# Fourteen middle passes of a pipelined transformer kernel: unrolled by Python, or run as a loop on each engine

## The chip, the cores and the metric

The kernel runs on one core of a Trainium2 chip. The metric is the device time of one execution, in microseconds. The kernel before takes 5123.8 us (median of 3 runs, 5122.44 to 5125.08).

## The reference

A batch of 16 items goes through one early-fusion transformer layer with 128 channels. Each item has 1024 image positions and 77 text positions, 1101 rows in all:

```python
h = tok(x, W)                                  # 29 features -> 128, plus position table
h = concatenate([h, txt(x_txt, tables, W)])    # 77 text rows from table lookups
h = h + attn(layernorm(h))                     # 8 heads of 64, full softmax over 1101 keys
h = h + ffn(layernorm(h))                      # shared SwiGLU expert, plus 2 of 8 routed experts
```

Everything is float32. The arithmetic of one item is the same as that of every other, and items don't depend on each other.

## The kernel before, in words

After a short setup (weights are transposed and split into high and low parts, text rows are computed), the kernel makes passes over the items. One pass has 108 steps, `ALL`, and does three things side by side: the attention of item b, the rest of the layer (`post`: projection, gate, experts, store) of item b-1, and the preparation (`prep`: load, embed, normalise, transpose) of item b+1. A step is one tile of 128 keys against one chunk of 368 queries for one pair of heads. In it TensorE computes two tiles of scores (lines 759 and 761, two matmuls each), and adds the step before to the output (`weigh`, line 778). ScalarE takes the exponential of the two tiles (line 867), GpSimd adds them up over keys (lines 1151 and 1155). The other work is cut into units ("v", "qk", "max", "up", "expert" and so on), which `plan` hands to the 108 steps. TensorE writes a unit's result into one of four PSUM banks (`work`), and VectorE or ScalarE takes it out.

There is no scheduler at run time: every engine has its own stream of instructions, written out in order, and they meet only at semaphores. The counts that they wait for grow over the whole program. `Segment.value` gives the count of a unit of pass `it`: `it * uses + before + order`. Where `b` and `it` are plain numbers, so is each count, and it stands in the waiting instruction. The code also accepts a `b` that is a value held in a register of the engine; then a count is worked out from it with register instructions on that engine, and the wait compares with a register.

Five kinds of pass exist, as the ends have less to do: `pro` (preparation alone), `first`, `loop` (14 passes, items 1 to 14), `last`, and `epi`. `run`, lines 616 to 626, calls them on each of five engines.

Of the kernel before, what the change touches and what calls it, by code (L numbers as in the profile page):

```python
# [30 lines left out]
B, HW, F = 16, 1024, 29  # L31
# [200 lines left out]
def fusion_kernel(nc, x, x_txt, tok_w, pos, nest, seg, txt_w, attn_w, head_w, ln_scale, ln_bias,  # L232
# [383 lines left out]
    def run(eng, step):  # L616

        def iteration(seg, it, b):
            for s in range(ALL):
                step(seg, it, b, s)  # L620
        iteration(pro, 0, -1)
        iteration(first, 0, 0)
        for b in range(1, B - 1):
            iteration(loop, b - 1, b)
        iteration(last, 0, B - 1)
        iteration(epi, 0, B)
# [12 lines left out]
    def _(pe):  # L639
# [157 lines left out]

        pe.wait_ge(prepared, PREPARED)
        run(pe, step)

    @block.scalar
    def _(act):
# [83 lines left out]

        act.wait_ge(prepared, PREPARED)
        run(act, step)

    @block.vector  # L890
    def _(dve):
# [230 lines left out]
        nc.vector.memset(four[:, 3:4], 3.0).then_inc(prepared, 1)  # L1122
        dve.wait_ge(prepared, PREPARED)
        run(dve, step)

    @block.gpsimd
# [120 lines left out]
```

## Time and profile before

| | |
|---|---|
| median of 3 runs | 5123.8 us |
| the profiled execution: own time, span | 5125.08 us, 5123.3 us |
| mean granted TensorE clock | 0.988 of full |
| TensorE busy (matmul) | 4931.4 us, 96% of the span |
| VectorE, ScalarE, GpSimd busy | 3809.5 us (74%), 2666.4 us (52%), 2800.9 us (55%) |
| DMA | 47.97 MB, mean 9 GB/s |

PE is TensorE's matmul side, PEld its weight loads, DVE VectorE, ACT ScalarE, POOL GpSimd, SP the engine that issues DMAs. A name with a q (PEldq, ACTq) is that engine's sequencer. Busy time leaves out semaphore, register and branch instructions. TensorE is busy in nine tenths or more of 38 of the 40 slices of the span; DMA is nearly idle after the setup.

### The profile page before, as it was taken

Reading aid. Unit: us, or ns where it says so; the run is one execution under the profiler, and the core shown is the slowest. Engines: PE = TensorE matmul, PEld = TensorE weight load, DVE = VectorE, ACT = ScalarE, POOL = GpSimd, SP = SyncE. Lnnn points to the kernel's source line nnn. Section 1 sums busy time; section 2 is a strip of 40 time slices with the busy share of each in tenths; the row PEclk is TensorE's granted clock in tenths of the full one; section 3 lists DMA queues with packets and bytes.
Section 4 is the critical chain, followed back from the end, with each engine's and each line's share of the span. In section 5 each row is a group of like instructions: output and inputs, shape, how many; then the busy total and the mean of one; then the engine's idle time right before and its main releaser. Section 6 shows DMA issues by size and latency. Waiting matters only on the chain. (4 is left out here: it accounts for less than half of the span.)

```text
span 5123.3 us, 75838 instructions
## 1 busy us (share of the span) xinstructions
PE 4931.4 (96%) x25829; PEld 3212.1 (63%) x25829; DVE 3809.5 (74%) x8495; ACT 2666.4 (52%) x6408; POOL 2800.9 (55%) x1611
## 2 busy tenths in 40 slices
PE   5999999999999999999999999999999999999997
PEld 3556666666666666666666666666666666666666
DVE  5667778777776777778777777777867777777765
ACT  2565555545545545555555455455455554554542
POOL 0665555555555555555555555555555555555552
PEclk7999999999999999999999999999999999999999
DMA  1000000000000000000000000000000000000000
GB/s 40 6 10 6 6 15 6 10 6 6 15 6 10 6 10 11 6 10 11 10 6 6 10 11 10 6 6 16 6 10 6 6 15 6 10 6 10 6 1 14
DMA packets 42886, 47.97 MB, mean 9 GB/s; under 512 B 26256, under 2 KB 34311, under 8 KB 42503
## 3 DMA queue, kind: packets, MB, share of 16 engines
q1 hardware_dynamic: 42503, 43.12, 2.7%
q8 instruction: 209, 3.42, 0.3%
q14 instruction: 174, 1.43, 0.1%
HBM read 23.45 MB, written 19.09 MB: 8 GB/s over the span
## 5 line engine op out<-in xcount | busy, mean ns | idle before, releaser
L1155 POOL TENSOR_TENSOR sums<-sums,probs 128x736 f32<-128x736 f32 (+3 forms) x1344 | 2389.6, 1778 | 1262.9 <-ACT probs L867 1236.5
L867 ACT ACTIVATE probs<-scores 128x368 f32<-128x368 f32 (+3 forms) x3456 | 1458.8, 474 | 1898.4 <-PE scores L761 1782.0
L925 DVE TENSOR_REDUCE part_max<-work 128x1 f32<-128x368 f32 (+3 forms) x3456 | 1655.7, 527 | 307.0 <-PE work L675 287.0
L778 PE MATMUL o_ps<-probs,values 128*64 128x368 f32 (+1 forms) x6912 | 1446.0, 497 | 0.0
L759 PE MATMUL scores<-q_a,k_a 128*128 128x368 f32 (+3 forms) x3456 | 1164.0, 337 | 5.8 <-DMA q_b<-max_rows 4.0
L761 PE MATMUL scores<-q_b,k_b 128*128 128x368 f32 (+3 forms) x3456 | 1139.6, 330 | 0.0
L675 PE MATMUL work<-k_a,q_a 128*128 128x368 f32 (+3 forms) x3456 | 1088.4, 378 | 50.2 <-DVE part_max L925 24.6
L675 PEld LDWEIGHTS work<-k_a,q_a 128*128 128x128 f32 (+1 forms) x3456 | 578.6, 185 | 778.0 <-issue 624.1
L1151 POOL TENSOR_TENSOR sums<-probs 128x736 f32<-128x736 f32 (+1 forms) x192 | 343.6, 1789 | 786.4 <-ACT probs L867 786.4
L759 PEld LDWEIGHTS scores<-q_a,k_a 128*128 128x128 f32 (+1 forms) x3456 | 636.1, 184 | 61.8 <-ACT probs L867 27.4
L761 PEld LDWEIGHTS scores<-q_b,k_b 128*128 128x128 f32 (+1 forms) x3456 | 636.4, 184 | 19.4
L969 DVE SCALAR_TENSOR_TENSOR h_out<-work,comb,h_out 128x128 f32<-128x128 f32 x1152 | 403.8, 351 | 269.0 <-PE work L734 234.7
L778 PEld LDWEIGHTS o_ps<-probs,values 128*64 128x64 f32 (+1 forms) x6912 | 347.5, 135 | 408.0 <-issue 302.1
L991 DVE RECIPROCAL sums<-sums 128x92 f32<-128x92 f32 (+1 forms) x768 | 542.8, 712 | 12.8 <-ACT sums L826 11.7
L915 DVE TENSOR_TENSOR k_b<-work,k_a 64x368 fp32r<-64x368 f32 (+1 forms) x384 | 204.4, 532 | 317.5 <-ACT k_a L822 313.9
L918 DVE TENSOR_TENSOR q_a<-work,q_b 64x368 fp32r<-64x368 f32 (+1 forms) x384 | 206.9, 539 | 149.7 <-ACT q_b L822 146.6
L734 PE MATMUL work<-down_hi,hid_hi 128*128 128x512 f32 x576 | 237.4, 412 | 0.4 <-DVE q_a L918 0.4
L734 PE MATMUL work<-down_hi,hid_lo 128*128 128x512 f32 x576 | 231.3, 402 | 0.0
L734 PE MATMUL work<-down_lo,hid_hi 128*128 128x512 f32 x576 | 231.0, 401 | 0.0
L813 ACT COPY values<-work 128x256 f32<-128x256 f32 x288 | 107.4, 374 | 193.0 <-PE work L662 192.6
L820 ACT CAST k_a<-work 64x368 fp32r<-64x368 f32 (+1 forms) x384 | 177.1, 461 | 29.4 <-PE work L669 23.5
L820 ACT CAST q_a<-work 64x368 fp32r<-64x368 f32 (+1 forms) x384 | 176.4, 459 | 21.9 <-PE work L669 17.1
(186 smaller groups left out, 5000.3 us busy)
## 6 DMA issues: line engine op xcount, KB each, us to landing
resid_rows<-h_in SPq DMA_DIRECT2D x16, 576.0 KB, 2.8
h_out<-resid_rows SPq DMA_DIRECT2D x16, 576.0 KB, 3.8
h_in<-in_pe_table_dram SPq DMA_DIRECT2D x16, 512.0 KB
out_dram<-h_out SPq DMA_DIRECT2D x16, 512.0 KB
q_b<-max_rows SPq DMA_DIRECT2D x128, 4.0 KB
q_b<-max_rows SPq DMA_DIRECT2D x128, 0.3 KB
counts<-in_x_dram SPq DMA_DIRECT2D x16, 116.0 KB, 2.8
out_raw<-n_expert_out_weight_dram SPq DMA_DIRECT2D x1, 1024.0 KB
```

The source lines that it names most:

```text
L675: mm = nc.tensor.matmul(w[0:n, 0:cw], q_a[p % 2][i][:, j * P:j * P + n], k_a[p % 2][i][:, c0:c0 + cw], start=True, stop=True)
L734: mm = nc.tensor.matmul(w, h[:, k2, cols], wt[:, k2, g * EG * D:(g + 1) * EG * D], start=(n == 0), stop=(n == len(ops) - 1))
L759: nc.tensor.matmul(o, k_a[p % 2][i][:, t * P:t * P + n], q_a[p % 2][i][:, c0:c0 + cw], start=True, stop=False)
L761: nc.tensor.matmul(o, k_b[p % 2][i][:, t * P:t * P + n], q_b[p % 2][i][:, c0:c0 + cw], start=False, stop=True).then_inc(scores_ready, 1)
L778: mm = nc.tensor.matmul(o_ps[64 * i:64 * i + 64, 0:cw], values[0:n, t, h * DH:(h + 1) * DH], probs[0:n, s % NP, i, 0:cw], start=(t == 0), ...
L820: nc.scalar.copy(a[p % 2][i][0:64, c0:c0 + cw], src)
L867: nc.scalar.activation(probs[0:n, s % NP, i, 0:cw], scores[0:n, h % SB, 0:cw], ACT.Exp, scale=DH ** -0.5).then_inc(probs_ready, 1)
L925: nc.vector.tensor_reduce(part_max[0:n, i * NT + j, c:c + 1], w[0:n, 0:keys], AX.X, ALU.max).then_inc(drained[k], 1)
L969: ins = nc.vector.scalar_tensor_tensor(out=o, in0=w[:, e * D:(e + 1) * D], scalar=comb[:, t, g * EG + e:g * EG + e + 1], in1=o, op0=ALU.mu ...
L991: nc.vector.reciprocal(inverse[:, cols], inverse[:, cols]).then_inc(s_chain, 1)
L1151: nc.gpsimd.tensor_tensor(acc, probs[:, (s - 1) % NP, :, 0:cw], probs[:, s % NP, :, 0:cw], ALU.add).then_inc(sums_done, 1)
L1155: nc.gpsimd.tensor_tensor(acc, acc, probs[0:n, s % NP, :, 0:cw], ALU.add).then_inc(sums_done, 1)
```

## The change

The 14 middle passes are no longer written out by Python. Each engine runs one body 14 times, with the item number `b` in a register:

```diff
         iteration(pro, 0, -1)
         iteration(first, 0, 0)
-        for b in range(1, B - 1):
+        with eng.Fori(1, B - 1) as b:
             iteration(loop, b - 1, b)
         iteration(last, 0, B - 1)
         iteration(epi, 0, B)
```

`Fori` puts a branch in front of the body, a few register instructions at its head, and at its end an addition and a compare-and-branch back to the head, on each engine by itself; there is no meeting of the engines. 13 of the 14 compare-and-branches jump back. The compute instructions of a pass, their order and the things they wait for stay the same. Counted in the program, the body of one pass holds these register instructions, single ones (`REGISTER_ALU`) and packed ones of 2 to 4 operations (`ISA`):

| engine | compute instructions and DMAs in the body | REGISTER_ALU | packed ISA |
|---|---|---|---|
| PE | 1295 (each issued as one or two pairs of weight load and matmul) | 427 | 118 |
| DVE | 525 | 247 | 11 |
| ACT | 399 | 477 | 6 |
| POOL | 100 | 74 | 109 |
| SP | 23 | 8 | 10 |

A register instruction can take over a wait, so the semaphore instructions of a pass fall: on PE from 116 to 70, on ACT from 129 to 32, on DVE from 100 to 43, on POOL from 96 to 11. Of those that now wait in a register instruction instead there are 49 on PE, 205 on ACT, 60 on DVE and 85 on POOL.

TensorE's stream at the seam between two passes, before: the end of step 107 (77 keys) and the start of step 0.

```order
L759 MATMUL scores<-q_a,k_a 77x366 [waits probs_ready]
L761 MATMUL scores<-q_b,k_b 77x366
L778 MATMUL o_ps<-probs,values 64x366 [waits probs_ready]
L778 MATMUL o_ps<-probs,values 64x366
L759 MATMUL scores<-q_a,k_a 128x368 [waits probs_ready,max_loaded]
L761 MATMUL scores<-q_b,k_b 128x368
```

The same in the changed kernel; first the end of the body:

```order
L759 MATMUL scores<-q_a,k_a 77x366 [waits probs_ready]
L761 MATMUL scores<-q_b,k_b 77x366
L767 ISA
L778 MATMUL o_ps<-probs,values 64x366 [waits probs_ready]
L778 MATMUL o_ps<-probs,values 64x366
L623 REGISTER_ALU
L623 COMPARE_AND_BRANCH
```

and its head, to which that branch jumps:

```order
L623 ISA
L598 ISA [waits max_loaded]
L759 MATMUL scores<-q_a,k_a 128x368 [waits probs_ready]
L761 MATMUL scores<-q_b,k_b 128x368
L598 REGISTER_ALU
L759 MATMUL scores<-q_a,k_a 128x368 [waits probs_ready]
```

Before, a semaphore instruction held the wait on `probs_ready` and the matmul that on `max_loaded`. Now `max_loaded` is waited for in a packed register instruction, behind the jump.

ScalarE's stream in two steps late in a pass, before (`probs_used` and `sums_done` free the buffer of probabilities, `scores_ready` says that the scores are there):

```order
L867 ACTIVATE probs<-scores 128x366 [waits scores_ready,sums_done,probs_used]
L867 ACTIVATE probs<-scores 128x366 [waits scores_ready]
L855 COPY heads_t<-o_ps 128x368 [waits probs_used]
L867 ACTIVATE probs<-scores 128x366 [waits scores_ready,sums_done,probs_used]
L867 ACTIVATE probs<-scores 128x366 [waits scores_ready]
```

and after:

```order
L867 ACTIVATE probs<-scores 128x366 [waits scores_ready]
L851 REGISTER_ALU
L855 COPY heads_t<-o_ps 128x368 [waits probs_used]
L598 REGISTER_ALU
L598 REGISTER_ALU [waits probs_used]
L866 REGISTER_ALU [waits sums_done]
L867 ACTIVATE probs<-scores 128x366 [waits scores_ready]
L866 REGISTER_ALU
L867 ACTIVATE probs<-scores 128x366 [waits scores_ready]
```

Before, one semaphore instruction waited for `scores_ready` and `sums_done` together, and the exponential for `probs_used`. Now the two buffer waits sit in register instructions, and the wait for the scores in the exponential itself.

## Rows read from the trace of the kernel before

**Rows 1.** The page: the span's busy time, and the queues that fetch instructions.
```profile
PE 4931.4 (96%) x25829; PEld 3212.1 (63%) x25829; DVE 3809.5 (74%) x8495; ACT 2666.4 (52%) x6408; POOL 2800.9 (55%) x1611
...
q8 instruction: 209, 3.42, 0.3%
q14 instruction: 174, 1.43, 0.1%
```

**Rows 2.** Busy time by stretch; four passes of the loop, one stretch each.
```profile
core 0: us, PE busy (x) PEld busy (x) DVE busy (x) ACT busy (x) POOL busy (x), PEclk, DMA share, GB/s
...
999.50:1310.90 311.40, 304.15 (x1611) 198.10 (x1609) 237.00 (x525) 165.94 (x400) 174.83 (x100) 1.00 0.03 9
1310.90:1623.80 312.90, 305.66 (x1613) 199.40 (x1611) 236.97 (x525) 166.04 (x400) 174.80 (x100) 0.99 0.03 9
1623.80:1935.20 311.40, 304.14 (x1611) 198.12 (x1609) 236.99 (x525) 165.99 (x399) 174.85 (x100) 1.00 0.03 9
1935.20:2248.20 313.00, 305.75 (x1613) 199.31 (x1611) 237.00 (x525) 166.08 (x400) 174.81 (x100) 0.99 0.03 9
```

**Rows 3.** Waits of PE's matmul side in one pass: us in total, times, longest.
```profile
PE work L675 <- DVE part_max L925: 1.7, 2, 1.4
PE work L711 <- DVE counts L1055: 1.5, 1, 1.5
PE work L718 <- DVE q_a L918: 1.3, 1, 1.3
...
PE work L723 <- DVE hid L957: 0.4, 1, 0.4
```

**Rows 4.** Timeline at the seam of two passes, PE, PEld, ACT and SP.
```profile
2241.81 0.77 SPq L1202 DMA_DIRECT2D q_b<-max_rows  x1
2242.70 0.44 SPq L1183 DMA_DIRECT2D h_out<-resid_rows  x1
2244.82 0.19 PEld L759 LDWEIGHTS scores<-q_a,k_a 128*128 128x128 f32 x1 [0.57 <-issue]
2245.10 0.33 PE L761 MATMUL scores<-q_b,k_b 128*128 128x368 f32 x1
2245.54 0.84 ACT L867 ACTIVATE probs<-scores 128x368 f32<-128x368 f32 x2 [0.79 <-PE scores L761]
2246.57 0.47 ACT L855 COPY heads_t<-o_ps 128x366 f32<-128x366 f32 x1 [0.18 <-PE o_ps L778]
2248.50 0.79 PE L778 MATMUL o_ps<-probs,values 128*64 128x368 f32 x4
```

**Rows 5.** Line 598, semaphore instructions from 2242.0 to 2243.5 us: min/median/max ns, first and last start.
```profile
L598 ACTq EVENT_SEMAPHORE  x1: 17/17/17, 2242.2 to 2242.2; - x1
L598 PEldq EVENT_SEMAPHORE  x1: 51/51/51, 2242.5 to 2242.5; - x1
```

**Rows 6.** DMA issues of the page and of the DMA view: KB each, us to landing.
```profile
counts<-in_x_dram SPq DMA_DIRECT2D x16, 116.0 KB, 2.8
...
tok_i<-in_x_txt_dram SPq DMA_DIRECT2D x1, 4.8 KB, 1.7
```

**Rows 7.** Busy time in 2.5 us of short matmuls near the end, columns as in Rows 2.
```profile
5037.50:5040.00 2.50, 2.50 (x25) 2.50 (x24) 1.91 (x7) 0.00 (x0) 0.00 (x0) 1.00 0.00 0
```

**Rows 8.** Line 867, the exponentials, in one pass: what they waited for and who for them.
```profile
  PE scores L761: 113.0, 67
  POOL sums L1155: 4.6, 2
...
  PEld o_ps L778: 6.1, 25
  PEld scores L759: 1.1, 3
```

**Rows 9.** Line 1183, the load of the residual: time from issue to landing.
```profile
DMA to landing us min/median/max: 3.5/3.8/5.4
```

## The prediction

> **What bounds the kernel now.** I read the page's busy line first. TensorE's matmul side is busy for 96% of the span, and nobody else passes 74% [rows 1]. Then I cut the span into passes. A pass of the loop takes 311.4 or 312.9 us in turn, with 304.2 or 305.7 us of matmul in it; the long ones have a granted clock of 0.99 and the short ones of 1.00 [rows 2]. So the 14 passes are about 14 x 312.1 = 4370 us of the 5125, each one is TensorE's work end to end, and its idle time is 7.2 us. The view of waits splits that: seven kinds of gap, nine gaps, 6.6 us in all (rows 3 shows four of the kinds, the longest and the shortest), each after VectorE or ScalarE, none longer than 1.5 us [rows 3]. The exponentials do not hold the matmuls: their releases appear only in front of weight loads, which run beside a matmul, 25 + 3 times and 7.2 us in a pass [rows 8], and there is no matmul row for them in rows 3.
>
> The change removes no compute instruction. It can cost time only where TensorE's queue runs dry, or where another engine becomes late by more than its margin. I price three things: the jump back, the register instructions, and the clock.
>
> **The jump back.** Instructions come by DMA. The two instruction queues moved 3.42 and 1.43 MB for 75,838 instructions, 64 bytes each, and q8's packets, 209 for 3.42 MB, hold 256 instructions each [rows 1]. TensorE's own pairs (2 x 25,829) need 3.3 MB of that, so q8 is TensorE's. A body of TensorE is some 2 x 1611 + 427 + 118 + 70 = 3837 instructions, 15 such packets. Before, the stream runs straight on and the next packet can be fetched ahead. At the jump back it may not be.
>
> What a fetch on demand costs, no row shows. I build it from two: a small DMA takes 1.7 us from issue to landing [rows 6], and a q8 packet occupies its engine for 0.003 x 16 x 5123 / 209 = 1.2 us [rows 1]. That makes 2.9 us. Behind it stand the two packed register instructions of the head, and I give the jump and the two together 0.3 us, from the nearest row, a semaphore instruction of TensorE's sequencer at 51 ns [rows 5]. So 3.2 us from the branch to the first weight load of the new pass.
>
> The Trainium skill says, in "Runtime: NRT & Kernel Launch", section "Instruction fetch mechanics", that a taken branch to a place outside the resident blocks waits for a DMA to bring that block, and calls this a reason to prefer full unrolling. "Advanced Engine Details and Errata", section "ISA Cache", gives 128 KB to TensorE, 2048 instructions, so by that page the head of a body of 3837 is gone at the jump. The trace of straight-line code can't show it; if the head did stay resident, the rival "nothing is lost" below would hold. The section "Control Flow Timing" of the same page gives about 108 ns for a compare-and-branch, which over 13 jumps would be an estimate of 1.4 us.
>
> What covers the 3.2 us is the lead of TensorE's sequencer over its array. At the seam the semaphore instruction of line 598 was passed at 2242.5, and the weight load that stands next in the stream started at 2244.82 [rows 4, 5]: a lead of 2.3 us. It was held there for `probs_ready`. In the changed stream no such wait stands ahead of the branch, so the lead there is at least as long. I take 2.3 us: 0.9 us stays open. The ends are 0, if the lead is 3.2 us or more, and 3.2, if nothing covers. 13 jumps x 0.9 = 12 us, between 0 and 42.
>
> The other engines jump too. ScalarE's exponentials of step 0 start at 2245.54 and end at 2246.38, the matmul that needs them starts at 2248.50 [rows 4]: 2.1 us to spare. The copy of line 855 ends at 2247.04 and has 1.5 us. ScalarE's own fetch overlaps its last exponentials, so a delay of 1 us there fits. VectorE has nothing to do at the seam until the first keys are cast. GpSimd runs behind and only has to free buffers. On SP the load of the residual goes out at 2242.70, lands 3.8 us later [rows 4, 9], and is first needed in step 4; 3 us more is hidden. `max_loaded` is waited for in TensorE's sequencer now. Its last DMA went out at 2241.81 [rows 4], and with 0.77 us of issue and 1.7 us of flight [rows 6] it is there by 2244.3, half a microsecond ahead of the matmul; as the fetch ends at about the same time, I add nothing.
>
> **The register instructions.** Can TensorE's sequencer carry them? In 2.5 us of short matmuls it delivered 24 to 25 pairs [rows 7], so a pair costs it 0.104 us at most. The 1611 pairs of a pass then need 168 us at most of 311. The 545 register instructions, if each cost as much as such a pair, need 57, less what 46 dropped semaphore instructions save. That is 225 of 311: on average it keeps up. The same sum for ScalarE: 483 instructions x 0.1 = 48 us, in a pass where it is busy 166 us of 312 [rows 2]; GpSimd 183 x 0.1 = 18 beside 175; VectorE 258 x 0.1 = 26 beside 237. They are worked off while the engine computes.
>
> What shows is a register instruction between a wait that holds the sequencer and the matmul that it lets go, with an empty queue. The view of rows 3 has nine such gaps in a pass. I give each one such instruction, 0.09 us: 0.8 us in a pass, x 14 = 11 us. The lower end is 0. For the upper end I let half of the 119 waits in PE's sequencer (70 + 49) lose their lead: 6 us in a pass, 84 us. I stay near the low end, since the one lead that I could read was 2.3 us, over twenty such instructions.
>
> **The clock.** A long pass costs 1.5 us more than a short one, at 0.99 of the clock instead of 1.00 [rows 2], and only every other pass is long. A new gap at the seam can make the clock fall in a short pass also: 0 to 7 x 1.5 = 10 us. I take 5.
>
> **Sum.** 12 + 11 + 5 = 28 us. The profiled execution took 5125.1 us; 5153. It is 1.3 us above the median of the runs, so 5152, +0.55%.
>
> **Rivals.**
> Nothing is lost (within 0.2%, that is 10 us, about what a measurement of this kernel can tell from no change). The sequencer's lead without the wait of 2242.5 grows over 3.2 us and swallows the jump, and the nine gaps take what they take now. For it: every engine but TensorE has room, and TensorE's lead was cut short by a wait that moves behind the jump. Against it: the max_loaded wait now empties the queue at the head. 5124 to 5134; I put 5129.
>
> Much more is lost. The fetches are not side by side: TensorE waits 3.2 us at its jump, then for a ScalarE or a VectorE that came to its own jump later and was late by as much again, and the lead that is lost shows for several steps. 13 x 6.4 = 83 us and 3 us a pass for the steps behind, 42 us: 5250. For it: the four engines' fetch time comes from a bare 1.7 us landing, and rows 6 has 2.8 for a larger one. Against it: the margins of 1.5 and 2.1 us in rows 4.
>
> It gets faster. Before, ScalarE's sequencer waited for the scores in a semaphore instruction and then had to hand over the exponential; the scores tile of 2245.10 ended at 2245.43 and the exponential began at 2245.54, 0.11 us later [rows 4]. Now the exponential waits in the queue itself. If 0.05 us were saved in each step that TensorE's weight loads wait for it, 28 times in a pass [rows 8], that is 1.4 us a pass, and if all the 7.2 us of these waits were matmul time in disguise, 100 us over 14 passes. It decides the sign only if these waits delay matmuls, which rows 3 denies, and if the jump is hidden. 5105.
>
> **How the numbers follow.** The forecast (a seam of 0.5 to 2.5 us, small losses behind) has 0.52, nothing lost 0.27, much more 0.15, faster 0.06. The forecast's own range is 5135 to 5195. The range for 8 in 10 runs from 5120, which leaves out the faster case, to 5225, which takes in the bound of 42 us for the jumps and 50 for the rest and leaves out the upper half of "much more". Slower by over 0.2%: 0.67. Within: 0.27. Faster: 0.06.
>
> **What would show each step.** q8 and q14 carry about as many bytes as before (the body is fetched again on each pass); if they fall to about a quarter, the body stays resident and the jump is cheap. At each of 13 seams a gap of about 1 us stands before the matmul of line 759 in step 0. The passes have the same busy time of PE as in rows 2 and differ by 1 to 3 us in length. ScalarE's exponentials still have over 1 us to spare. If instead the loss is spread over all steps, with small gaps before lines 759 or 778, the sequencer can't carry the register instructions and my second term is wrong. If passes are as long as before, the first is.

## The result: slower by 86 us, three times the forecast

The changed kernel takes 5210.8 us (5208.5 to 5214.7), the kernel before 5124.4 in the same comparison. The ratio is 1.0171, with an interval of 1.0156 to 1.0185. The forecast was 5152 us, in a range of 5120 to 5225. The direction is right, the size is not: +28 us forecast, +86 measured.

The page of the changed kernel. Against [rows 1] TensorE's matmul side is busy 33.6 us longer for the same instructions, and both instruction queues carry more bytes:

```profile
span 5214.6 us, 92843 instructions
PE 4965.0 (95%) x25829; PEld 3227.2 (62%) x25829; DVE 3832.6 (73%) x8495; ACT 2665.8 (51%) x6408; POOL 2796.0 (54%) x1611
q8 instruction: 262, 4.29, 0.4%
q14 instruction: 260, 2.13, 0.1%
L759 PE MATMUL scores<-q_a,k_a 128*128 128x368 f32 (+3 forms) x3456 | 1170.2, 339 | 61.1 <-issue 41.5
```

The passes, cut at the same matmul as in [rows 2]. Columns as there; the last row is the one pass of the loop's body without a jump back in it:

```profile
2287.60:2607.50 319.90, 308.37 (x1613) 200.64 (x1611) 238.73 (x526) 166.41 (x401) 174.47 (x100) 0.98 0.03 9
2607.50:2925.80 318.30, 306.43 (x1611) 199.21 (x1609) 238.47 (x525) 165.53 (x399) 174.47 (x100) 0.99 0.03 9
4522.40:4834.10 311.70, 304.36 (x1613) 198.19 (x1610) 238.12 (x524) 164.94 (x398) 174.52 (x100) 1.00 0.03 9
```

Thirteen passes hold a seam. They last 317.4 to 320.4 us, 319.0 on average, where 312.1 stood before: 13 x 6.9 = 89 of the 91 us by which the two profiled executions differ. (By the medians of the runs it is 86 / 13 = 6.6 us a seam.) The pass without a seam runs the same body with the same register instructions and takes 311.7 us, 0.2 to 0.3 more than a short pass before. So the trace alone says that the loss sits at the jump.

The seam itself, TensorE's matmuls in order of time (start, duration, engine, line, operation; in brackets the idle time ahead and what the profile puts it down to):

```profile
2599.15 0.43 PE L759 MATMUL scores<-q_a,k_a 128*128 128x368 f32 x1 [1.72 <-DMA q_b<-max_rows]
2599.41 0.33 PE L761 MATMUL scores<-q_b,k_b 128*128 128x368 f32 x1
2602.22 0.46 PE L759 MATMUL scores<-q_a,k_a 128*128 128x368 f32 x1 [2.49 <-ACT probs L867]
```

There are two gaps, not one. Over the 13 seams the first is 1.4 to 2.2 us (mean 1.83) and the second 2.2 to 2.75 (mean 2.45), 4.28 us together. Both releasers in the brackets mislead, as the experiments show. The line with the loop's own instructions (operation, count, duration min/median/max in ns) shows what TensorE's sequencer did:

```profile
L623 PEldq COMPARE_BRANCH  x14: 83/3964/4285, 683.6 to 4828.4; - x14
L623 ACTq COMPARE_BRANCH  x14: 40/45/45, 685.3 to 4830.1; - x14
```

A branch that isn't taken costs TensorE 83 ns, a taken one 4.0 us. ScalarE's branch record is short, but its next work starts late all the same. Behind each seam the clock falls. Stretches of 4 us around it (granted clock is the third number from the right):

```profile
2590.00:2594.00 4.00, 4.00 (x24) 2.40 (x23) 3.43 (x7) 1.97 (x5) 3.75 (x3) 1.00 0.01 1
2598.00:2602.00 4.00, 0.59 (x2) 0.46 (x3) 0.00 (x0) 0.48 (x1) 1.08 (x1) 0.88 0.26 104
2602.00:2606.00 4.00, 3.78 (x11) 2.24 (x11) 0.00 (x0) 1.27 (x3) 0.00 (x0) 0.50 0.02 4
2606.00:2610.00 4.00, 4.00 (x18) 2.18 (x17) 1.08 (x2) 3.23 (x9) 1.40 (x1) 0.77 0.01 2
```

0.50 is the lower of TensorE's two levels, 1.2 GHz in place of 2.4. In 4 us it starts 11 matmuls where 24 ran before the seam. So the 6.9 us a pass are 4.3 us of idle time and 2.6 us of slower matmuls; in the busy line, 13 x 4.28 = 56 us of gaps and 33.6 us more busy time, 89 us again.

### The profile page after: what moved, and what is told of

The parts are those of the page before. It is cut to its first block and busy times, and to the rows that moved or that the text cites. A ratio compares the mean times of both kernels' runs of the same rounds, so it can differ in the third digit from the quotient of the medians.

```text
span 5214.6 us, 92843 instructions
## 1 busy us (share of the span) xinstructions
PE 4965.0 (95%) x25829; PEld 3227.2 (62%) x25829; DVE 3832.6 (73%) x8495; ACT 2665.8 (51%) x6408; POOL 2796.0 (54%) x1611
## 3 DMA queue, kind: packets, MB, share of 16 engines
q8 instruction: 262, 4.29, 0.4%
q14 instruction: 260, 2.13, 0.1%
## 5 line engine op out<-in xcount | busy, mean ns | idle before, releaser
L675 PE MATMUL work<-k_a,q_a 128*128 128x368 f32 (+3 forms) x3456 | 1089.6, 378 | 48.0 <-DVE part_max L925 24.4
L820 ACT CAST q_a<-work 64x368 fp32r<-64x368 f32 (+1 forms) x384 | 176.2, 459 | 29.3 <-PE work L669 24.4
```

The source lines that it names most:

```text
L675: mm = nc.tensor.matmul(w[0:n, 0:cw], q_a[p % 2][i][:, j * P:j * P + n], k_a[p % 2][i][:, c0:c0 + cw], start=True, stop=True)
L820: nc.scalar.copy(a[p % 2][i][0:64, c0:c0 + cw], src)
```

## The experiments

Two theories came out of the trace. One says that the second gap is ScalarE's jump, in series with TensorE's, as the profile's releaser has it. The other says that both gaps are TensorE's own. Besides, it was open whether the lower clock belongs to the fetch or to any idle time, and whether the register instructions cost anything.

### Prefetching the jump, and half as many jumps

```
-        with eng.Fori(1, B - 1) as b:
+        with nc.Fori(1, B - 1, engines=OrderedEngineSet([eng.engine]), hint_back_edge=True) as b:
```

> Every engine's loop gets a branch-prefetch hint as the first instruction of each trip, so that the head of the body is fetched ahead of the jump. Nothing else differs from the changed kernel. Theory A (the loss is the fetch on demand at the jump: TensorE's and ScalarE's compare-and-branch and what follows take about 4 us each, 4.2 us of TensorE idle and 2.4 us of matmul time at the lower clock behind it, 13 times): gaps and clock dips at the seams go, 5124 to 5135 us. Rival B (the price is the jump itself or the register instructions, not the fetch): 5205 to 5215 us.

Measured: 5137.3 us (5135.1 to 5141.9), ratio 1.0025 (1.0016 to 1.0035). The hint is one instruction at the top of each trip. No seam has a gap over 0.15 us any more. TensorE's branch, same columns as above:

```profile
L624 PEldq COMPARE_BRANCH  x14: 88/357/389, 681.1 to 4747.0; - x14
```

4.0 us have become 0.36, so the price of the jump is the fetch on demand. The passes are 311.7 or 313.4 us; each is about 0.35 us longer than its counterpart before, and 8 of the first 13 are of the long kind in place of 6: some 8 us in all. The last pass, whose branch falls through, has a gap of 1.16 us some 4 us behind that branch and is 1.8 us longer than before. Together that is the 10 us by which the two profiled spans differ, and most of the 12 us that are left over in the medians.

```
-        with eng.Fori(1, B - 1) as b:
-            iteration(loop, b - 1, b)
+        with eng.Fori(1, B - 2, 2) as b:
+            iteration(loop, b - 1, b)
+            iteration(loop, b, b + 1)
```

> One trip of the loop holds two passes: 7 trips, 6 jumps back in place of 13, the same register instructions in nearly all steps. Theory A (6.6 us at each jump, nothing elsewhere): 5124 + 6 x 6.6 = 5164 us, with passes of 318.7 and 312.1 us in turn. Rival C (the loss comes from the register instructions spread over the steps): 5205 us or more, passes all alike.

Measured: 5158.9 us (5158.0 to 5159.2). Two passes, the first without a seam, the second with one:

```profile
1005.90:1317.70 311.80, 304.48 (x1613) 198.26 (x1611) 238.09 (x524) 165.01 (x399) 174.38 (x100) 1.00 0.03 9
1317.70:1634.60 316.90, 306.80 (x1613) 199.39 (x1611) 238.25 (x526) 166.31 (x401) 174.51 (x100) 0.99 0.03 9
```

Passes inside a trip, with register waits in every step, take 311.5 to 313.2 us, as before the change. The cost goes with the number of jumps, 6 x 5.6 = 34 us; a seam is 1 us cheaper here than 6.6, and its two gaps are 4.0 us in place of 4.3. A spread over the steps is excluded.

### Whose jump is it?

Each engine's stream was given the loop or the unrolled form by itself (shown for TensorE; the second kernel names ScalarE):

```
-        with eng.Fori(1, B - 1) as b:
-            iteration(loop, b - 1, b)
+        if eng.engine == mybir.EngineType.PE:
+            with eng.Fori(1, B - 1) as b:
+                iteration(loop, b - 1, b)
+        else:
+            for b in range(1, B - 1):
+                iteration(loop, b - 1, b)
```

> Only TensorE runs the loop with its jump; the four other engines' streams are unrolled as before. Theory A1 (ScalarE's return from its own jump sets the end of the whole stall, and TensorE's jump lies inside it): the gap at a seam falls from 4.2 to 1.7 us; 5124 + 13 x 1.7 = 5146 us if the clock holds, up to 5178 if it still falls by 2.4 us a seam. Theory A2 (the two stalls add up, 1.7 from TensorE and 2.5 from ScalarE, each by itself): the same here. My recorded step (TensorE's jump alone, 0.9 us each): 5136 us.

> Only ScalarE runs the loop with its jump; TensorE and the others are unrolled. Theory A1 (ScalarE comes back 4.2 us after its branch whatever TensorE does, and sets the end of the stall): the gap at a seam stays 4.2 us, now all in front of the second scores matmul: 5200 to 5211 us, about the changed kernel. Theory A2 (stalls add up): 2.5 us a seam, 5124 + 13 x (2.5 to 4.9) = 5157 to 5188 us. My recorded step (ScalarE has room for a delay): 5124 us.

Measured: TensorE alone 5210.3 us (5208.8 to 5211.3), ratio 1.0166; ScalarE alone 5141.4 (5135.8 to 5146.8), ratio 1.0031. Both theories that I had written down are wrong: TensorE's jump alone costs everything, and ScalarE's alone a fifth of it. The seam with TensorE alone in the loop, where line 763 is what line 759 was (starts of matmuls, then the branch):

```profile
2596.47 0.43 PE L763 MATMUL scores<-q_a,k_a 128*128 128x368 f32 x1 [1.68 <-issue]
2597.19 0.48 ACT L871 ACTIVATE probs<-scores 128x368 f32<-128x368 f32 x1 [2.54 <-PE scores L765]
2599.63 0.46 PE L763 MATMUL scores<-q_a,k_a 128*128 128x368 f32 x1 [2.56 <-issue]
L624 PEldq COMPARE_BRANCH  x14: 83/3850/4393, 683.1 to 4821.3; - x14
```

ScalarE has its exponential ready to go at 2597.19, there is no jump in its stream, and the second gap stands there all the same, now with "issue" as its releaser. It begins after eight or nine instructions of the new trip. The trace's packet records say what it is. TensorE reached the branch at 2592.49. A packet of 16 KB ran on its instruction queue from 2593.68 to 2595.17, and the new trip's first instruction appears at 2596.26. The next packet ran from 2596.95 to 2598.17, and the matmul followed at 2599.63. So two blocks of 256 instructions were fetched one after the other. The loop's head lies a few instructions ahead of a block's end, and the second block was asked for only when the first had arrived.

ScalarE's jump alone leaves this in front of the matmuls (a seam of that kernel):

```profile
2568.41 0.85 ACT L871 ACTIVATE probs<-scores 128x368 f32<-128x368 f32 x2 [2.89 <-issue]
2568.94 0.43 PE L763 MATMUL scores<-q_a,k_a 128*128 128x368 f32 x1 [0.52 <-ACT probs L871]
2574.72 0.44 PE L763 MATMUL scores<-q_a,k_a 128*128 128x368 f32 x1 [0.38 <-ACT probs L871]
```

A stall of 2.7 to 3.3 us shrinks to 0.3 to 1.0 us before one matmul and 0.4 before another. In the medians that costs 16 us, 1.25 a seam; passes are 313.5 us on average in place of 312.1. When TensorE jumps too, this is hidden inside TensorE's own stall: 5210.3 with TensorE alone in the loop, 5210.8 with all five engines.

### Where the head lies in its block

```
-        with eng.Fori(1, B - 1) as b:
+        with nc.Fori(1, B - 1, engines=OrderedEngineSet([eng.engine]), hint_back_edge=False,
+                     head_slot={eng.engine: 0}) as b:
```

> The changed kernel, with the head of every engine's loop placed at the first slot of a block of 256 instructions; no hint. In the trace of the changed kernel TensorE stalls twice at each seam, 1.7 us before the first and 2.5 us before the second scores matmul, eight or nine instructions behind the head. Theory D (after a jump two blocks are fetched one after another, because the head lies a few instructions ahead of a block's end): the second gap goes, 4.2 us become about 1.7 and the clock's 2.4 us behind it shrink or stay: 5124 + 13 x (1.7 to 4.1) = 5146 to 5178 us. Rival E (the second gap is ScalarE's own jump, in series with TensorE's): both gaps stay, 5205 to 5215 us.

> The same with the head 17 instructions ahead of a block's end on every engine. Theory D: the second gap is back, a little further into the pass and shorter by the time of a few more matmuls: 5195 to 5215 us. Rival E: the same as with the head at a block's start, whatever that gave.

> Hint and head at a block's start together. The hint alone gave 5137 us, with no seam gap over 0.15 us. Theory D: the block behind the head was fetched in time there, so the slot adds nothing: 5125 to 5137 us. If the hint covers one block only and the rest of its 12 us is the second: 5125 us.

Measured: head at slot 0 of a block 5175.8 us (5174.3 to 5178.0); at slot 239, 17 instructions ahead of the block's end, 5196.5 (5192.8 to 5199.5); slot 0 with the hint 5145.2 (5140.2 to 5149.6). With slot 0 one gap is left, and the second scores matmul (line 761 here) follows at once:

```profile
2582.01 0.43 PE L761 MATMUL scores<-q_a,k_a 128*128 128x368 f32 x1 [1.95 <-issue]
2582.27 0.33 PE L763 MATMUL scores<-q_b,k_b 128*128 128x368 f32 x1
2582.44 0.33 PE L761 MATMUL scores<-q_a,k_a 128*128 128x368 f32 x1
L624 PEldq COMPARE_BRANCH  x15: 82/3693/4097, 369.5 to 4786.9; - x15
```

The branch still takes 3.7 us. With slot 239 the second gap is back, further in and shorter, 0.6 to 1.6 us. This is the theory of two fetches in series, and moving the head alone took 35 us off the changed kernel. The packets say so too: with slot 0 TensorE's queue carried 249 packets in place of 262, one less for each of the 13 jumps. The hint needs no slot: together they were slower than the hint by itself, by 8 us. One part of that is known, a last pass of 316.6 us in place of 313.2 (the 13 passes ahead of it are equal, 312.75 us on average in both); the rest stays open.

### Idle time without a jump: whose is the clock?

```
         for b in range(1, B - 1):
             iteration(loop, b - 1, b)
+            if eng.engine == mybir.EngineType.PE and b < B - 2:
+                for k in range(120):
+                    eng.wait_ge(max_ready, 1)
```

A first attempt, with 60 additions to a register in that place, told nothing: none of them appears in the trace, presumably dropped as unused. It measured 5126.0 us, the kernel before.

> The kernel before, unrolled, no jump; at each of the same 13 seams TensorE's sequencer gets 60 additions to a register of its own, 6 to 6.6 us of sequencer time at 0.10 to 0.11 us each, 3.7 to 4.3 us of it beyond its lead of 2.3 us. Theory F (the clock falls for 6.8 us because TensorE was idle, whatever the cause): 5124 + 13 x (4 + 2.4) = 5207 us, with dips of the granted clock behind each seam. Rival G (the dip comes with the fetch): 5124 + 13 x 4 = 5176 us and no new dips.

The waits above stay in the program, two to an instruction.

> The kernel before, unrolled, with no jump; at each of the same 13 seams TensorE's sequencer gets 60 more semaphore instructions whose waits are long fulfilled, 0.106 us each by the spacing of such instructions in the trace: 6.4 us, 4.1 us beyond a lead of 2.3 us. Theory F (the clock falls behind a seam because TensorE stood idle there, whatever the cause): 5124 + 13 x (4.1 + 2.4) = 5209 us. Rival G (the fall belongs to the jump and its fetches): 5124 + 13 x 4.1 = 5177 us, no new dips. If the trace shows no gap at the seam, the run says nothing on the clock but puts the lead above 6.4 us.

> The same with 38 such instructions a seam: 4.0 us, 1.7 us beyond the lead, as large as the single gap that the loop with its head at a block's start left. Theory F with a fall as in that kernel (3.5 us a pass in all): 5124 + 13 x 3.5 = 5170 us; if a gap of this length leaves the clock alone: 5146 us. Rival G: 5146 us.

Measured: 5209.2 us (5208.5 to 5211.3) with 120 waits, 5166.6 (5165.6 to 5168.2) with 76. In the first, the gap at the seam and stretches of 4 us around it:

```profile
2600.05 0.64 PE L762 MATMUL scores<-q_a,k_a 128*128 128x368 f32 x1 [4.18 <-issue]
2590.00:2594.00 4.00, 4.00 (x24) 2.50 (x24) 2.04 (x4) 2.32 (x6) 3.72 (x2) 1.00 0.01 2
2598.00:2602.00 4.00, 1.95 (x6) 1.41 (x8) 0.00 (x0) 0.83 (x2) 0.00 (x0) 0.71 0.00 0
2602.00:2606.00 4.00, 4.00 (x13) 2.33 (x11) 0.53 (x1) 2.26 (x6) 0.00 (x0) 0.50 0.01 4
```

No jump, no fetch on demand, and the same fall to 0.50. A gap of 4.1 to 4.4 us cost 6.4 us a seam, (5209.2 - 5126.6) / 13; the changed kernel's 4.3 us cost 6.6. A gap of 1.8 to 2.0 cost (5166.6 - 5126.6) / 13 = 3.1. At a seam the clock fell behind the idle time, whatever had caused it. The run also checks the lead: 60 instructions at 0.106 us are 6.4 us of sequencer time, 4.2 came out as a gap, so the lead was 2.2 us; 2.3 had been read from [rows 4, 5].

### What is left over

```
-        with eng.Fori(1, B - 1) as b:
-            iteration(loop, b - 1, b)
+        if eng.engine == mybir.EngineType.PE:
+            with nc.Fori(1, B - 1, engines=OrderedEngineSet([eng.engine]), hint_back_edge=True) as b:
+                iteration(loop, b - 1, b)
+        else:
+            for b in range(1, B - 1):
+                iteration(loop, b - 1, b)
```

> Only TensorE loops, with the prefetch hint; the four other engines are unrolled. With the hint on all engines the kernel took 5137 us, 12 above the unrolled one. If that rest is ScalarE's or another engine's jump (ScalarE's loop alone cost 16 us): 5125 to 5129 us. If it is TensorE's (the hint instruction, the head's instructions, the clock): 5135 to 5139 us.

Measured: 5133.3 us (5129.3 to 5137.1), ratio 1.0013 (1.0003 to 1.0023), between the two answers. TensorE's hinted jump costs 7 us; the other engines' add some 5.

The three engines that are neither TensorE nor ScalarE:

```
-        with eng.Fori(1, B - 1) as b:
-            iteration(loop, b - 1, b)
+        if eng.engine not in (mybir.EngineType.PE, mybir.EngineType.Activation):
+            with eng.Fori(1, B - 1) as b:
+                iteration(loop, b - 1, b)
+        else:
+            for b in range(1, B - 1):
+                iteration(loop, b - 1, b)
```

> VectorE, GpSimd and SP run the loop with their jumps; TensorE and ScalarE are unrolled. By my recorded steps their jumps are hidden: 5122 to 5128 us. Rival H (one of them is late by 4 us at its jump and holds the matmuls by as much as ScalarE does, 1.25 us a seam): 5140 us.

Measured: 5108.2 us (5106.7 to 5110.4), ratio 0.9967 (0.9954 to 0.9979). It was faster than the kernel before, which nothing written down had foreseen. Its passes are nearly all 310.6 us, with 5.6 us idle in place of 7.2. Two things differ inside a pass, and the first gains nothing.

**The clock and the ranking of the experts.** In nearly every pass of the faster kernel the clock falls in the 63rd microsecond, and the scores, the exponentials and GpSimd's additions behind it come about 1.5 us later. So GpSimd's addition no longer starts in the middle of VectorE's chain of small operations that ranks the experts. The first and the last of three such operations, each with the addition beside it, in the kernel before:

```profile
2314.29 1.78 POOL L1155 TENSOR_TENSOR sums<-sums,probs 128x732 f32<-128x732 f32 x1 [0.71 <-ACT probs L867]
2314.48 1.63 DVE L1046 TENSOR_TENSOR rank<-rank,beats 128x18 f32<-128x18 f32 x1
2318.25 1.76 POOL L1155 TENSOR_TENSOR sums<-sums,probs 77x732 f32<-77x732 f32 x1 [0.21 <-ACT probs L867]
2318.31 1.73 DVE L1048 TENSOR_SCALAR rank<-rank 128x36 f32<-128x36 f32 x1
```

and in the faster one:

```profile
2308.37 0.18 DVE L1050 TENSOR_TENSOR rank<-rank,beats 128x18 f32<-128x18 f32 x1
2309.22 0.18 DVE L1052 TENSOR_SCALAR rank<-rank 128x36 f32<-128x36 f32 x1
2309.69 1.76 POOL L1159 TENSOR_TENSOR sums<-sums,probs 128x732 f32<-128x732 f32 x1 [2.23 <-ACT probs L871]
```

Three operations of 0.18 us take 1.6 to 1.7 each when they meet GpSimd's additions, each ends just as the addition does, and the wait of TensorE for the counts behind the chain (1.5 us a pass) is gone when they don't meet. The Trainium skill, in "SBUF — State Buffer", section "SBUF: two separate sides", says that GpSimd and VectorE, where VectorE works in a 2-port mode or has two inputs in SBUF, share a port pair as an exclusive lock that one instruction holds from start to end; the trace agrees, 0.18 us alone and 1.7 beside an addition.

But this is no gain. The fall costs the matmuls what the missing wait gives back. The kernel before has two such passes itself, with the fall at the same place and without the collision; one of them, beside the pass behind it in [rows 2] (311.40 us with 304.15 us of matmul):

```profile
688.10:999.50 311.40, 305.58 (x1611) 198.79 (x1609) 236.31 (x525) 166.04 (x399) 174.84 (x100) 0.99 0.03 9
```

It also shows that the clock falls elsewhere than behind long gaps: in the 12 us ahead of this fall TensorE has no gap over 0.1 us. What does cost time, 1.5 us, is a fall that avoids no collision. The kernel before has one at the 102nd microsecond of 6 passes, the long ones; the faster kernel has one, in its first pass (312.4 us).

**A race late in the pass.** Some 286 us into a pass VectorE scales the heads (`heads_t`) as GpSimd starts an addition. The kernel before, then the faster one:

```profile
2533.68 1.76 POOL L1155 TENSOR_TENSOR sums<-sums,probs 77x736 f32<-77x736 f32 x1 [1.94 <-ACT probs L867]
2533.78 2.06 DVE L997 TENSOR_TENSOR heads_t<-sums,heads_t 128x368 f32<-128x368 f32 x1
2527.84 2.17 POOL L1159 TENSOR_TENSOR sums<-sums,probs 77x736 f32<-77x736 f32 x1 [1.95 <-ACT probs L871]
2527.86 0.53 DVE L1001 TENSOR_TENSOR heads_t<-sums,heads_t 128x368 f32<-128x368 f32 x1
```

In the first VectorE waits for GpSimd (2.06 us), in the second GpSimd for VectorE (2.17 us in place of 1.76). Where VectorE waits, it is late with the maxima behind (`part_max`), and the four matmuls of line 675 that need their banks cost 1.2 us more. Against the kernel before 0.8 of it is left, as the passes are 0.3 us behind up to there. So 14 x 0.8 = 11 us of the race and 5 x 1.5 = 8 of the clock make up the 18.6 us by which the 14 passes are shorter.

Is the gain a property of that program? Three more kernels and a repeat (the first two with only VectorE, or only GpSimd, in the condition of the diff above; the third with TensorE in the hinted loop, VectorE, GpSimd and SP in the plain one, ScalarE unrolled):

> Only VectorE loops. In the kernel with VectorE, GpSimd and SP in the loop the gap of 1.5 us before the router's transpose (it waits for VectorE's counts) was gone in every pass, because three small VectorE operations no longer ran into GpSimd's additions (0.18 us in place of 1.7 us each), and the low clock fell at another place. Theory I (VectorE's waits, now in its queue, shift it by tenths of a microsecond, and that picks the better pattern): 5105 to 5112 us. Theory J (it is GpSimd's): 5125 us here.

> Only GpSimd loops. Theory I: 5125 us. Theory J: 5105 to 5112 us. Theory K (neither alone: which pattern a program falls into hangs on small shifts of any engine): anything between, with both patterns of passes in one run.

> TensorE loops with the prefetch hint, VectorE, GpSimd and SP loop without it, ScalarE is unrolled. If the gain belongs to the three engines' loops and TensorE's hinted jump costs its 7 us: 5112 to 5118 us. If the good pattern needs TensorE's old stream: 5130 to 5135 us.

> The kernel that took 5108 us again, beside five rounds of the one before: 5106 to 5111 us if the pattern is a fixed property of the program; a spread over 5106 to 5127 us if it falls now into one and now into the other.

Measured, beside 5123.0 us for the kernel before (5121.2 to 5127.4 in 33 runs): VectorE alone 5125.6 (5124.2 to 5130.0); GpSimd alone 5123.5, spread from 5105.2 to 5129.9; the mixture 5132.7 (5126.8 to 5142.4); and the same kernel as above 5128.8, spread from 5112.4 to 5134.4 in 11 runs. The gain did not repeat. A profiled execution of the repeated kernel has both outcomes of the race in it. Two passes, both with the ranking collision and without a fall of the clock, and the race in each:

```profile
686.70:998.60 311.90, 304.24 (x1613) 198.15 (x1611) 239.07 (x525) 165.90 (x399) 174.14 (x100) 1.00 0.03 9
2873.60:3184.30 310.70, 303.55 (x1611) 198.22 (x1609) 237.53 (x525) 165.88 (x400) 174.54 (x100) 1.00 0.03 9
972.63 1.76 POOL L1159 TENSOR_TENSOR sums<-sums,probs 77x736 f32<-77x736 f32 x1 [1.95 <-ACT probs L871]
972.65 2.13 DVE L1001 TENSOR_TENSOR heads_t<-sums,heads_t 128x368 f32<-128x368 f32 x1
3159.59 2.18 POOL L1159 TENSOR_TENSOR sums<-sums,probs 77x736 f32<-77x736 f32 x1 [1.95 <-ACT probs L871]
3159.62 0.53 DVE L1001 TENSOR_TENSOR heads_t<-sums,heads_t 128x368 f32<-128x368 f32 x1
```

The two records start 0.02 to 0.03 us apart in all passes of this kernel, and VectorE gets ahead in 6 of 14. It does so in 14 of 14 in the profiled executions of 5108 us and of GpSimd alone (5105.2 us), in 4 of the mixture, and in none of the kernel before, where VectorE's record starts 0.10 us behind GpSimd's. The execution with GpSimd alone shows that VectorE's and SP's loops are not needed for it. Why the two records come closer together was not found out, nor what decides where in a pass the clock falls. No experiment moved either on purpose, so these prices are read from traces alone. No kernel tried beats the kernel before in a way that repeats.

## The prediction, step by step

**What bounds the kernel.** Right. Passes are TensorE's work, and the idle time and the clock of TensorE explain 89 of the 91 us.

**The jump back.** This is the step that failed. It had 3.2 us for the fetch and the head, less a lead of 2.3 us, so 0.9 us a seam and 12 us in all. Three of its assumptions can be told apart now:
- The fetch. A taken branch lasts 3.95 us on average, where 2.9 + 0.3 had been put together from a landing and a packet. The packet was right, 0.9 to 1.4 us over the 13 seams of the changed kernel. What stands around it was not: 1.0 to 1.9 us from the branch to the packet, and 1.4 to 1.6 from its end to the next instruction. Some 2.9 us lie around the packet, and 1.7 had been allowed.
- The lead. 2.3 us was right: 2.2 by the run with 60 semaphore instructions. The first gap is then 3.95 + 0.2 - 2.3 = 1.85 us, and 1.83 was measured.
- The number of fetches. One was assumed. The head lies a few instructions ahead of a block's end, so there were two, in series, and nothing covered the second: 2.45 us. That is the larger error. The prediction had 256 instructions to a packet; it never asked where in a block the head falls.

Together 4.28 us in place of 0.9, 56 us in place of 12, beyond the upper end of 42 that the prediction gave to the jumps. The ScalarE part ("a delay of 1 us fits") missed too: its stall is 2.7 to 3.3 us, and alone it costs 1.25 us a seam. It cost nothing here only because TensorE stood still anyway. VectorE, GpSimd and SP were rightly priced at nothing: with those three in the loop the kernel gave 5108 and 5129 us, and no gap at a seam.

The Trainium skill, in "Runtime: NRT & Kernel Launch", section "Instruction fetch mechanics", says that a taken branch out of the resident blocks waits for a DMA; the trace agrees, 83 ns for the branch that falls through and a median of 3964 over all 14, 357 with the hint.

**The register instructions.** 11 us were forecast, and hardly any was lost. The pass without a jump takes 311.7 us and the short passes inside the trips of two 311.5 to 311.8, beside 311.4 to 311.5 before; if all of that were theirs, it would be some 4 us. The sum by which the sequencer carries them on average was right; the 0.09 us behind each of the nine waits were not, and TensorE's waits for `part_max` at line 675 are 24.4 us in the whole kernel, beside 24.6 before: the two passes of the changed kernel that stand above have 1.7 us of them each, as in [rows 3].

**The clock.** The direction was right and the term far too small: 5 us against 33.6 us more busy time. I had scaled it from the difference between long and short passes, 1.5 us, and only for every other pass. With a gap of 1.8 to 2.0 us the whole price of a seam is 3.1, with one of 4.2 us it is 6.4. The term hung on the size of the gap, so the error in the jump came back in it.

**The rivals.** "Much more is lost" was nearest, in size (5250) and in its opening words, fetches one after another. Its mechanism was not what happened: it put the second fetch on ScalarE or VectorE and priced 42 us of after-effects in the steps behind, and there are none. The faster case speaks of exponentials that wait in the queue. The trace shows that quicker hand-over, a median of 0.04 us from the end of the scores to the exponential in place of 0.12, and it brought nothing, as the prediction said of [rows 3].

**What would show.** The bytes of the instruction queues were the right sign. They even rose, to 4.29 and 2.13 MB from those of [rows 1]. Of TensorE's 53 more packets 27 are its register instructions (7001 more instructions in the trace), and the other 26 are two a jump, one of which goes with the head at slot 0. "A gap of about 1 us" was the test that told at once that the term was off.

## What to carry to other kernels

Before a long unrolled body is turned into a loop, price each jump as one fetch on demand (4 us for TensorE here), less the sequencer's lead, plus a second one if the head lies near the end of a block of 256 instructions, plus what the clock takes after the idle time (here 2.0 to 2.6 us on a gap of 4.3). Prefetch hints took 74 of 86 us back, and the head at a block's start 35. A releaser in the profile is a guess from semaphores: where a sequencer stall stands behind a gap, look at the branch record and try one engine at a time. And repeat a small gain before building on it: the one of 0.33% found here in 6 runs was the outcome of a race of hundredths of a microsecond.

## What the runs showed that was not expected

- A taken branch of TensorE: 3.95 us, 0.36 with a prefetch hint; one that falls through 0.083.
- Fetches behind a jump are not overlapped: the second packet starts 0.7 us after the first instruction of the new trip.
- A gap of 4.2 us at a seam, by whatever cause, puts the granted clock at 0.50 behind it. The matmuls then take 2.0 us longer in the unrolled kernel with added waits (4957.1 us busy in place of 4931.4, over 13 seams) and 2.6 in the changed one.
- A semaphore instruction whose wait is long fulfilled takes 0.106 us of TensorE's sequencer: 60 of them 6.4 us.
- VectorE's operations of 0.18 us take 1.6 to 1.7 us beside GpSimd's additions. Whether it is VectorE or GpSimd that waits can hang on 0.02 us, and it can differ from pass to pass of one execution.
